# Five shared tiles ahead of the sorted ones and seven behind, two row buffers, and a router that stands elsewhere in the last round

## The chip, the core and the metric

The kernel runs on one core of a Trainium2 chip. The metric is the time of the device in microseconds for one execution; lower is better. The core's engines are TensorE (PE, matrix products and transposes), VectorE (DVE), ScalarE (ACT), GpSimd (POOL) and SyncE (SP, which here only issues transfers). Each engine works through its own list of instructions in order; engines wait for one another by semaphores.

## What is computed

One early-fusion block on 32 images of 3 x 64 x 64 with 32 text tokens each. It makes 16 image tokens per image, joins them with the text (48 tokens per sequence, 1536 in all, width 256), adds sparse attention and then a feed-forward part with a shared expert and two of eight routed experts for each token:

```python
h = tok(x, ln1_w, W, ln2_w)                       # patches, layernorm, 768 -> 256, layernorm, position
h = concatenate([h, txt], axis=1)                 # (32, 48, 256)
h = h + attn(layernorm(h), ...)                   # 16 heads of 16; all 48 keys fit the 64 of top_k
xf = layernorm(h).reshape(1536, 256)
shared = gelu(xf @ shared_w1 + shared_b1) @ shared_w2 + shared_b2          # 256 -> 1024 -> 256
sel_w, sel_idx = top_k(softmax(xf @ router_w + router_b), 2)
sel_w = sel_w / (sum(sel_w) + 1e-9)
out = h + shared + sum over e of combine[:, e] * (gelu(xf @ exp_w1[e] + b1[e]) @ exp_w2[e] + b2[e])
```

## The kernel before

**Attention.** Four rounds (`ROUNDS`), each of 8 images, 384 tokens, three tiles of 128 rows. A round has four units u = 0..3, and unit n = 4 i + u goes through all engines: `scores(n)` on PE, `shift(n)` on DVE (bias, maximum, subtraction), `exps(n)` on ACT, `denominators(n)` on DVE, `multiply(n)` on POOL, `transpose_probs(n)` on PE, `put(n)` on ACT, `attend(n)` on PE, `heads_out(n)` on ACT. The order of each engine is written out by hand, and other work is placed between the units: the output projection of the round before (`output`, L1297), its residual and layernorm (`residual`, `tail_spread`, `tail_root` on POOL, `tail_normalise`), the transposes of the result (`transpose_xf`) and the router.

**Router.** For round i: `route(i)` on PE, `router_logits(i)` on DVE, `router_exp(i)` on ACT (L691), `choose(i)` on DVE (L908: softmax, the two best, `cnt`), `gates(i)` (L929), `rank(i)` on PE (L1330: how many rows of each expert come before each row), `slots(i)` on DVE (L937: the row each token goes to), and `scatter(i, ...)` on POOL (L506), which writes the rows to `rows` in memory with indirect transfers, six for a round, 24 in all. After round 3 come `totals` on PE and `places` and `tables` on DVE, which say which expert each sorted tile needs (`need`, `row_i`).

**Tiles.** The feed-forward part goes through `ALL_TILES` = 43 tiles of 128 rows: `FIRST` = 6 shared tiles, then 31 sorted tiles (each of one expert, `SLOT_TILES`), then the other 6 shared tiles. SP loads the rows of tile t into the one buffer `xs` (`load`, L350) and stores y of sorted tiles (`store`, L356). PE does, for each t, `layer1(t)` (12 products of 128 x 512, in two banks), `x_transpose(t + 1)` (L1468), `layer2(t - 2)` (24 products), `h_transpose(t - 1)` (8 transposes). From tile `FIRST` on this is a loop of six tiles a turn that reads `need` from memory by register. Every fp32 operand is split into a high and a low part (`x_hi`, `x_lo`, `h_hi`, `h_lo`; POOL does it for the weights, `split_layer`, into `ring`). DVE does `bias1(t)`, `x_evac(t + 1)`, the output of tile t - 2 and `h_evac(t - 1)`; ACT does `x_evac(t + 1)`, `h_evac(t - 1)` and `gelu(t)`, with a table load ahead of gelu and another ahead of the copy that follows.

**End.** When all sorted y are stored, POOL gathers two rows of `ys` for every token (24 indirect transfers, L597, `home_i` from `homes` on DVE), in a ring of 8 buffers, and DVE adds them to `h` with their gates (`combine`, L1125) in the order of `GROUPS` (L256): group b is combined when the b-th of the last shared tiles is added (`add_shared`, L1192). SP stores each tile of the output.

The hand-over between attention and tiles is the list behind `last = ROUNDS - 1` on each engine. On SP:

```python
for n in range(4):
    load(FIRST + n, rows_t, sorted_row(n))
with sp.Fori(4, SLOT_TILES) as n:
    load(FIRST + n, rows_t, sorted_row(n))
    store(n - 4)
```

Of the kernel before, what the change touches and what calls it, by code (L numbers as in the profile page):

```python
# [15 lines left out]
P = 128  # L16
# [33 lines left out]
FIRST = 6  # L50
# [41 lines left out]
def program(nc, a, out):  # L92
    ctx = ExitStack()
    with ctx:
# [100 lines left out]
        xs = sb("xs", [P, D])  # L195
        raw = sb("raw", [P, SPLIT])

        with ExitStack() as middle:
# [33 lines left out]
            "xs_loaded", "x_tr", "x_high", "x_put", "l1", "hp_ready", "gelu", "h_tr", "ht_hi", "ht_put", "l2", "y_ready",  # L232
# [23 lines left out]
        GROUPS = ([0], [1, 2], [3, 4], [5, 6, 7], [8, 9], [10, 11])  # L256
# [41 lines left out]
        def _(sp):  # L298
# [51 lines left out]
            def load(t, table, row, first=False):  # L350

                if not first:
                    sp.wait_ge(S["x_tr"], t)
                sp.dma_start(xs[:], table[bass.ds(row, 1)].rearrange("o p d -> (o p) d")).then_inc(S["xs_loaded"], 16)
# [15 lines left out]
            load(0, own_t, 0, first=True)  # L370
            with sp.Fori(1, FIRST) as t:
                load(t, own_t, t)
            for i in range(2, ROUNDS):
                store_round(i)

            sp.wait_ge(S["tables_ready"], 1)
            sp.wait_ge(S["scattered"], 16 * TOP * TILES)
            for n in range(4):
                load(FIRST + n, rows_t, sorted_row(n))
            with sp.Fori(4, SLOT_TILES) as n:  # L380
                load(FIRST + n, rows_t, sorted_row(n))
                store(n - 4)
            sp.wait_ge(S["xf_stored"], 16 * ROUNDS)
            for n in range(4):
                load(SORTED + n, own_t, FIRST + n)
                store(SLOT_TILES - 4 + n)
            for n in range(4, TILES - FIRST):
                load(SORTED + n, own_t, FIRST + n)
# [7 lines left out]
        def _(pool):  # L396
# [166 lines left out]
            scatter(1, 0, 2)  # L563
            tail_root(last)
            scatter(1, 2, EACH)
# [37 lines left out]
        def _(act):  # L603
# [102 lines left out]
            for i in range(ROUNDS):  # L706
                before, after = i > 0, i + 1 < ROUNDS
                for u in range(UNITS):
# [10 lines left out]
                    if i > 1 and u == (1 if after else 0):  # L719
                        router_exp(i - 2)  # L720
# [39 lines left out]
            x_evac(1)  # L760
            gelu(0)
            router_exp(ROUNDS - 1)
# [11 lines left out]
        def _(dve):  # L774
# [200 lines left out]
            for i in range(ROUNDS):  # L975
                before, after = i > 0, i + 1 < ROUNDS
                for u in range(UNITS):
# [167 lines left out]
            tail_spread(last)  # L1145
            tail_normalise(last)
# [8 lines left out]
            bias1(1)  # L1155
            slots(last)
            x_evac(2)
# [60 lines left out]
        def _(pe):  # L1218
# [206 lines left out]
            for i in range(ROUNDS):  # L1425
                before, after = i > 0, i + 1 < ROUNDS
                for u in range(UNITS):
# [40 lines left out]
            def x_transpose(t, first=False):  # L1468
                pe.wait_ge(S["xs_loaded"], 16 * (t + 1))
# [4 lines left out]
                for k in range(KD):  # L1474
                    last = t_.transpose(ps[:, 5, P * k:P * (k + 1)], xs[:, P * k:P * (k + 1)], ident[:])  # L1475
# [51 lines left out]
            last = ROUNDS - 1  # L1527
            for n in range(R_TILES):
                output(last, n)
            x_transpose(0, first=True)  # L1530
# [106 lines left out]
```

## Time and profile before

| | |
|---|---|
| median of 3 runs | 500.25 us (499.7 to 504.09) |
| the profiled execution's own time | 499.97 us |
| its span, first to last instruction | 498.0 us |
| PE busy | 436.2 us (88%), 5020 matmuls |
| weight loads of PE | 375.7 us (75%) |
| DVE / ACT / POOL busy | 281.1 / 282.5 / 266.9 us |
| mean granted clock of PE | 0.941 of full speed |
| chain that ended last | PE 63%, issue 10%, POOL 9%, DVE 8%, DMA 6%, ACT 2% |

The page also has the span in 40 slices of 12.45 us:

```profile
PE   2585878897987776999999999999999999999992
PEclk9797999797797797999999999999999999999998
```

Each digit is the busy share of a slice in tenths, 9 being 90% or more; PEclk is the clock granted to PE in tenths of full speed. Attention fills about the first 14 slices and the tiles those from the 17th on. Times of instructions are counted from the start of the span. A wait is shown in brackets behind the instruction that stood idle before it, with what released it; "issue" is a wait for nothing that the profile shows.

### The profile page before, as it was taken

The numbers are of one execution on the slowest core, as the hardware profiler recorded it, in microseconds if no ns is written. First come the engines' busy times: TensorE is split into PE (matmuls) and PEld (weight loads), VectorE is DVE, ScalarE is ACT, GpSimd is POOL, SyncE is SP. The second block draws the span as 40 slices with busy tenths as digits, with TensorE's granted clock in tenths as the row PEclk, the third lists the DMA queues.
The fourth block names the chain that finished last, engine by engine and source line by source line (L and its number), as shares of the span: only waits on it lengthen the run. The fifth ranks groups of instructions, "written<-read, shape, count | busy, mean of one in ns | idle before, by whom it ended". The sixth has DMA issues, their size and how long they took to land.

```text
span 498.0 us, 14970 instructions
## 1 busy us (share of the span) xinstructions
PE 436.2 (88%) x5020; PEld 375.7 (75%) x5021; DVE 281.1 (56%) x744; ACT 282.5 (57%) x477; POOL 266.9 (54%) x284
## 2 busy tenths in 40 slices
PE   2585878897987776999999999999999999999992
PEld 2454657576766665998989888898889999999982
DVE  4608457596486576866545445455444554546774
ACT  1121453444343245487667777787767877777850
POOL 5206334356063485898679798687972460001771
PEclk9797999797797797999999999999999999999998
DMA  8405634353251036444364643646544121111443
GB/s 256 154 3 198 225 110 142 117 173 119 92 197 37 22 107 221 145 132 141 125 203 146 202 168 129 222 109 225 168 127 144 67 42 42 42 37 47 131 143 107
DMA packets 41850, 64.95 MB, mean 130 GB/s; under 512 B 4753, under 2 KB 33041, under 8 KB 41809
## 3 DMA queue, kind: packets, MB, share of 16 engines
q0 software_dynamic: 9664, 33.82, 21.1%
q1 hardware_dynamic: 30720, 30.03, 18.5%
q10 hardware_dynamic: 1424, 0.51, 0.5%
q8 instruction: 30, 0.49, 0.4%
q14 instruction: 12, 0.09, 0.1%
HBM read 41.41 MB, written 22.94 MB: 129 GB/s over the span
## 4 chain that ended last, share of the span: by engine, by line
PE 63%; issue 10%; POOL 9%; DVE 8%; DMA 6%; ACT 2%; POOLq 0%; SPq 0%; DVEq 0%; ACTq 0%
PE ps L1484 40%; PE ps L1513 6%; POOL raw L597 4%; DMA xs<-rows 4%; PE ps L1278 4%; PE ps L1244 2%; PE ps L1293 2%; PE ps L1372 2%; PE ps L1475 2%; POOL rows L513 1%; DVE lg L863 1%; PE ps L1403 1%; PE ps L1310 1%; POOL pr L494 1%; DMA raw<-ys,home_i 1%
## 5 line engine op out<-in xcount | busy, mean ns | idle before, releaser
L1484 PE MATMUL ps<-ring,h_hi 128*128 (+1 forms) x672 | 131.3, 288 | 2.3 <-issue 2.2
L1484 PE MATMUL ps<-ring,x_hi 128*128 (+1 forms) x344 | 121.1, 413 | 3.5 <-DVE x_lo L1078 2.0
L1484 PEld LDWEIGHTS ps<-ring,h_hi 128*128 128x128 f32 x672 | 106.1, 188 | 3.6 <-issue 3.5
L428 POOL TENSOR_TENSOR ring<-raw,ring 128x1024 fp32r<-128x1024 f32 x40 | 95.8, 2394 | 3.0
L1484 PE MATMUL ps<-ring,h_lo 128*128 (+1 forms) x336 | 94.6, 282 | 0.0
L742 ACT CAST h_hi<-ps 128x512 fp32r<-128x512 f32 x84 | 45.2, 590 | 70.5 <-PE ps L1513 70.4
L1088 DVE TENSOR_TENSOR hp<-ps,b1s 128x512 f32<-128x512 f32 x86 | 55.3, 685 | 46.3 <-PE ps L1484 44.7
L1484 PEld LDWEIGHTS ps<-ring,x_hi 128*128 128x128 f32 x344 | 66.2, 193 | 18.0 <-issue 3.8
L1484 PE MATMUL ps<-ring,x_lo 128*128 (+1 forms) x172 | 69.2, 402 | 0.0
L1484 PEld LDWEIGHTS ps<-ring,h_lo 128*128 128x128 f32 x336 | 63.8, 190 | 0.0
L1096 DVE TENSOR_TENSOR h_lo<-ps,h_hi 128x512 fp32r<-128x512 f32 x84 | 54.0, 684 | 16.5 <-ACT h_hi L742 16.4
L751 ACT ACT_TABLE_LOAD x42 | 53.9, 1283 | 0.7
L597 POOL DMA_INDIRECT raw<-ys,home_i x24 | 23.2, 967 | 57.2 <-DVE home_i L1037 50.2
L736 ACT ACT_TABLE_LOAD x41 | 52.6, 1283 | 0.7
L751 ACT ACTIVATE hg<-hp 128x512 f32<-128x512 f32 x86 | 49.7, 624 | 1.1 <-DVE hp L1088 0.6
L1513 PE MATMUL ps<-ident,hg 128*128 128x128 f32 x344 | 44.6, 273 | 0.0
L423 POOL TENSOR_SCALAR ring<-raw 128x1024 fp32r<-128x1024 f32 x40 | 42.2, 1054 | 0.6
L1513 PEld LDWEIGHTS ps<-ident,hg 128*128 128x128 f32 x344 | 38.6, 140 | 0.4 <-issue 0.4
L1484 PEld LDWEIGHTS ps<-ring,x_lo 128*128 128x128 f32 x172 | 33.4, 194 | 6.3
L1103 DVE TENSOR_TENSOR y<-ps,b2s 128x256 f32<-128x256 f32 x37 | 15.7, 425 | 35.6 <-PE ps L1484 35.6
L1078 DVE TENSOR_TENSOR x_lo<-ps,x_hi 128x256 fp32r<-128x256 f32 x43 | 18.2, 423 | 26.3 <-ACT x_hi L736 26.1
L513 POOL DMA_INDIRECT rows<-xf,slot_i x24 | 25.4, 1059 | 10.7 <-issue 10.7
(148 smaller groups left out, 604.8 us busy)
## 6 DMA issues: line engine op xcount, KB each, us to landing
raw<-in_exp_w POOLq DMA_DIRECT2D x16, 1024.0 KB, 6.0
rows<-zero SPq DMA_DIRECT2D x24, 512.0 KB, 4.2
raw<-in_shared_w POOLq DMA_DIRECT2D x4, 1024.0 KB, 6.1
b1s<-in_exp_b POOLq DMA_DIRECT2D x8, 512.0 KB, 7.2
xs<-rows SPq DMA_DIRECT2D x31, 128.0 KB
ys<-y SPq DMA_DIRECT2D x31, 128.0 KB, 1.7
px<-in_patches SPq DMA_DIRECT2D x4, 384.0 KB, 6.2
own<-xf SPq DMA_DIRECT2D x4, 384.0 KB, 4.0
```

What stands on the lines that cost most here:

```text
L423: g.tensor_scalar(dst(0), piece, 1.0, 0.0, ALU.mult, ALU.add).then_inc(S["w_hi"], 1)
L428: g.tensor_tensor(dst(SPLIT), piece, dst(0).bitcast(F32), ALU.subtract).then_inc(S["w_lo"], 1)
L513: g.indirect_dma_start(rows, bass.IndirectOffsetOnAxis(slot_i[:, c, j:j + 1], 0), xf[:, j, :], None).then_inc(S["scattered"], 16)
L597: g.indirect_dma_start(yr[:, n % YR_BUFS, c, :], None, ys, bass.IndirectOffsetOnAxis(home_i[:, c, j:j + 1], 0))\
L736: s.copy(x_hi[:].rearrange("p k c -> p (k c)"), ps[:, 5, 0:KD * P]).then_inc(S["x_high"], 1)
L742: s.copy(hidden(t)[0][:, 4 * n:4 * n + 4].rearrange("p k c -> p (k c)"), ps[:, 2 + n, :])\
L751: s.activation(hg[:, 512 * n:512 * (n + 1)], hp[:, 512 * n:512 * (n + 1)], ACT.Gelu)\
L1088: e.tensor_tensor(hp[:, 512 * n:512 * (n + 1)], ps[:, n, :], b1s[:, bass.ds(s_, 1), 512 * n:512 * (n + 1)] .rearrange("p o f -> p (o f)"), ...
L1096: e.tensor_tensor(lo[:, 4 * n:4 * n + 4].rearrange("p k c -> p (k c)"), ps[:, 2 + n, :], hi[:, 4 * n:4 * n + 4].rearrange("p k c -> p (k c ...
L1278: last = t_.matmul(side("Q", w, R_TOK), w_t[:, w, k, P * k_out:P * (k_out + 1)], xn_t[:, k, :, 0:SEQ], start=k == 0, stop=k == KD - 1)
L1484: ins = t_.matmul(dst, x_part[:, k, :], w_part, start=(k, c) == (0, 0), stop=(k, c) == (chunks - 1, 2))
L1513: last = t_.transpose(ps[:, 2 + n, P * k:P * (k + 1)], hg[:, c:c + P], ident[:])
```

## The change

`FIRST` becomes 5, so that five shared tiles stand ahead of the 31 sorted ones and seven behind. `xs` gets two buffers, each with its own semaphore; the load of tile t waits until tile t - 2 has been transposed, and SP keeps five loads ahead of the stores where it kept four. The loop on PE still starts at tile 6 and has six turns; tile 5, the first sorted one, is written out ahead of it.

In the last attention round the router of round 1 and `slots(0)` stand at unit 1 behind `shift(14)` (they stood at unit 0), `choose(1)` at unit 3 (unit 1), and `gates(1)` behind the last `tail_spread`. `output(2, 0)` and `output(2, 1)` stand ahead of `attend` of unit 1 and `output(2, 2)` behind unit 2 (all three stood behind unit 2); `rank(1)` stands behind the last unit. POOL's first four scatters stand behind the last `multiply`, and the scatters of round 1 all behind the last `tail_root`. In the hand-over `rank(2)` stands ahead of `layer1(1)`, `x_transpose(2)` behind `totals`, `x_evac(2)` on DVE ahead of `slots(3)`, and ACT's last `router_exp` ahead of its first `gelu`. `GROUPS` has seven groups, the first of them empty.

```diff
-FIRST = 6
+FIRST = 5
-        xs = sb("xs", [P, D])
+        xs = sb("xs", [P, 2, D])
-        GROUPS = ([0], [1, 2], [3, 4], [5, 6, 7], [8, 9], [10, 11])
+        GROUPS = ([], [0, 1], [2, 3, 4], [5, 6, 7], [8, 9], [10], [11])
@@ SP
-            def load(t, table, row, first=False):
-                if not first:
-                    sp.wait_ge(S["x_tr"], t)
-                sp.dma_start(xs[:], table[bass.ds(row, 1)].rearrange("o p d -> (o p) d")).then_inc(S["xs_loaded"], 16)
+            def load(t, b, table, row):
+                reach(sp, S["x_tr"], t - 1)
+                sp.dma_start(xs[:, b], table[bass.ds(row, 1)].rearrange("o p d -> (o p) d"))\
+                    .then_inc((S["xs0_loaded"], S["xs1_loaded"])[b], 16)
-            load(0, own_t, 0, first=True)
-            with sp.Fori(1, FIRST) as t:
-                load(t, own_t, t)
+            for t in range(FIRST):
+                load(t, t % 2, own_t, t)
             for i in range(2, ROUNDS):
                 store_round(i)
+            AHEAD = 5
             sp.wait_ge(S["tables_ready"], 1)
             sp.wait_ge(S["scattered"], 16 * TOP * TILES)
-            for n in range(4):
-                load(FIRST + n, rows_t, sorted_row(n))
-            with sp.Fori(4, SLOT_TILES) as n:
-                load(FIRST + n, rows_t, sorted_row(n))
-                store(n - 4)
+            for n in range(AHEAD):
+                load(FIRST + n, (FIRST + n) % 2, rows_t, sorted_row(n))
+            with sp.Fori(0, (SLOT_TILES - AHEAD) // 2) as pair:
+                for c in range(2):
+                    n = 2 * pair + AHEAD + c
+                    load(FIRST + n, (FIRST + AHEAD + c) % 2, rows_t, sorted_row(n))
+                    store(n - AHEAD)
@@ POOL
             multiply(UNITS * last + 1)
-            scatter(0, 0, 2)
             multiply(UNITS * last + 2)
-            scatter(0, 2, 4)
             multiply(UNITS * last + 3)
+            scatter(0, 0, 4)
             tail_root(last - 1)
             scatter(0, 4, EACH)
             for n in range(R_TILES):
                 keep(last - 1, n)
-            scatter(1, 0, 2)
             tail_root(last)
-            scatter(1, 2, EACH)
+            scatter(1, 0, EACH)
@@ ACT
-                    if i > 1 and u == (1 if after else 0):
+                    if i > 1 and u == 1:
                         router_exp(i - 2)
             x_evac(1)
+            router_exp(ROUNDS - 1)
             gelu(0)
-            router_exp(ROUNDS - 1)
@@ DVE
-                    if i > 1 and u == (1 if after else 0):
+                    if i > 1 and u == 1:
                         router_logits(i - 2)
-                    if not after and u == 0:
+                    if not after and u == 1:
                         slots(0)
-                    if i > 1 and u == (2 if after else 1):
+                    if i > 1 and u == (2 if after else 3):
                         choose(i - 2)
-                        gates(i - 2)
+                        if after:
+                            gates(i - 2)
             tail_spread(last)
+            gates(last - 2)
             tail_normalise(last)
             bias1(1)
+            x_evac(2)
             slots(last)
-            x_evac(2)
             h_evac(0)
@@ PE
+                    if not after and u == 1:
+                        output(i - 1, 0)
+                        output(i - 1, 1)
                     attend(n)
-                    if not after and u == 2:
-                        pe.wait_ge(S["logits"], n + 1)
-                        rank(1)
-                    if before and u == (1 if after else 2):
+                    if before and after and u == 1:
                         for m in range(R_TILES):
                             output(i - 1, m)
+                    if not after and u == 2:
+                        output(i - 1, 2)
-            def x_transpose(t, first=False):
-                pe.wait_ge(S["xs_loaded"], 16 * (t + 1))
+            def x_transpose(t, b, turn, first=False):
+                pe.wait_ge((S["xs0_loaded"], S["xs1_loaded"])[b], 16 * (turn + 1))
             last = ROUNDS - 1
+            pe.wait_ge(S["logits"], UNITS * ROUNDS)
+            rank(last - 2)
             for n in range(R_TILES):
                 output(last, n)
@@ after transpose_xf(last, ...)
-            x_transpose(1)
+            x_transpose(1, 1, 0)
             route(last)
+            rank(last - 1)
             layer1(1, need_of(1))
-            rank(last - 1)
-            x_transpose(2)
-            h_transpose(0)
             rank(last)
             totals()
+            x_transpose(2, 0, 1)
+            h_transpose(0)
             pe.wait_ge(S["rank_read"], last)
-            for t in range(2, FIRST):
+            for t in range(2, FIRST + 1):
+                if t == FIRST:
+                    pe.wait_ge(S["tables_ready"], 1)
                 layer1(t, need_of(t))
-                x_transpose(t + 1)
+                x_transpose(t + 1, (t + 1) % 2, (t + 1) // 2)
                 layer2(t - 2)
                 h_transpose(t - 1)
-            pe.wait_ge(S["tables_ready"], 1)
-            with pe.Fori(0, (ALL_TILES - 1 - FIRST) // TURN) as turn:
-                first_t = TURN * turn + FIRST
+            with pe.Fori(0, (ALL_TILES - 2 - FIRST) // TURN) as turn:
+                first_t = TURN * turn + FIRST + 1
```

## Rows read from the trace of the kernel before

**Rows 1.** Timeline of DVE, last attention round: start, us, line, operation, [idle before <- releaser].

```profile
153.39 0.18 DVE L900 TENSOR_TENSOR g_lg<-ps,rb 128x24 f32<-128x24 f32 x1 [5.36 <-PE ps L1355]
```

**Rows 2.** Timeline of ACT: the exponential of unit 13, the router's last one.

```profile
150.48 0.53 ACT L664 ACTIVATE lg<-lg 128x384 f32<-128x384 f32 x1
...
187.30 0.22 ACT L693 ACTIVATE g_exp<-g_lg 128x24 f32<-128x24 f32 x1
```

**Rows 3.** Timeline of POOL: probabilities of unit 13, first and last of twelve scatters.

```profile
155.69 1.11 POOL L494 TENSOR_TENSOR pr<-lg,rs 128x64 f32<-128x64 f32 x3 [7.30 <-DVE rs L874]
...
192.86 1.04 POOL L513 DMA_INDIRECT rows<-xf,slot_i  x1 [4.35 <-issue]
...
206.90 2.35 POOL L513 DMA_INDIRECT rows<-xf,slot_i  x1 [0.30 <-issue]
```

**Rows 4.** Busy time by stretch: length; PE, PEld, DVE, ACT, POOL; clock; DMA; GB/s.

```profile
160.00:170.00 10.00, 8.01 (x158) 6.46 (x153) 4.24 (x19) 2.51 (x7) 4.29 (x8) 0.53 0.12 43
```

**Rows 5.** Timeline of DVE in the hand-over: slots(2), places, then bias1(2).

```profile
191.19 0.18 DVE L940 TENSOR_TENSOR where<-ps,base 128x24 f32<-128x24 f32 x1 [3.66 <-PE ps L1340]
...
197.63 0.15 DVE L1013 COPY n_e<-ps 128x8 f32<-128x8 f32 x1
...
202.88 1.29 DVE L1088 TENSOR_TENSOR hp<-ps,b1s 128x512 f32<-128x512 f32 x2
```

**Rows 6.** The chain that ended last, in time: layer1(2), a row load.

```profile
196.78 4.51 PE ps L1484 x12
...
250.04 6.92 DMA xs<-rows
```

**Rows 7.** Timeline of PE's weight loads: x_transpose of tiles 10, 11 and 12.

```profile
249.27 0.37 PEld L1475 LDWEIGHTS ps<-ident,xs 128*128 128x128 f32 x2
...
257.00 0.20 PEld L1475 LDWEIGHTS ps<-ident,xs 128*128 128x128 f32 x2 [1.01 <-DMA xs<-rows]
...
263.65 0.37 PEld L1475 LDWEIGHTS ps<-ident,xs 128*128 128x128 f32 x2
```

**Rows 8.** Waits of PE's weight loads, 200 to 478 us: total, times, longest.

```profile
PEld ps L1484 <- issue: 2.9, 4, 1.0
PEld ps L1475 <- DMA xs<-rows: 2.9, 5, 1.0
```

**Rows 9.** The chain that ended last, in time: first gather, last landing.

```profile
457.74 1.06 POOL raw L597
...
487.02 4.89 DMA raw<-ys,home_i
```

**Rows 10.** Timelines of PE and DVE at the end.

```profile
488.36 0.27 PE L1484 MATMUL ps<-ring,h_hi 128*128 x1
...
489.03 0.42 DVE L1192 TENSOR_TENSOR h<-ps,h 128x256 f32<-128x256 f32 x1
...
491.94 1.01 DVE L1125 SCALAR_TENSOR_TENSOR h<-raw,gate,h 128x256 f32<-128x256 f32 x2 [1.46 <-DMA raw<-ys,home_i]
```

**Rows 11.** Timeline of PE in the last attention round.

```profile
154.54 0.37 PE L1403 MATMUL ps<-p_t,v 48*32 48x48 f32 x22 [0.64 <-issue]
...
158.31 1.80 PE L1372 MATMUL ps<-k_t,qx 32*32 32x16 f32 x96
160.04 1.02 PE L1403 MATMUL ps<-p_t,v 48*32 48x48 f32 x64
162.49 1.53 PE L1383 MATMUL ps<-ident,pr 128*112 128x128 f32 x6 [1.42 <-POOL pr L494]
...
165.72 4.60 PE L1310 MATMUL ps<-w_t,o_t 128*128 128x256 f32 x12
...
173.21 2.83 PE L1310 MATMUL ps<-w_t,o_t 128*128 128x256 f32 x12 [0.75 <-ACT o_t L683]
```

**Rows 12.** Waits of SP's queue, 100 to 240 us.

```profile
SPq L377 <- DMA rows<-xf,slot_i: 1.0, 1, 1.0
```

**Rows 13.** The page's DMA issues: count, size, median us to landing.

```profile
ys<-y SPq DMA_DIRECT2D x31, 128.0 KB, 1.7
```

More of the change, by code:

```diff
@@ L231, in program @@
             "xf_stored", "rank_mm", "rank_read", "count_mm", "cnt_ready", "slots_ready", "tables_ready", "homes_ready", "scattered", "w1_ready", "w2_ready",
-            "xs_loaded", "x_tr", "x_high", "x_put", "l1", "hp_ready", "gelu", "h_tr", "ht_hi", "ht_put", "l2", "y_ready",
+            "xs0_loaded", "xs1_loaded", "x_tr", "x_high", "x_put", "l1", "hp_ready", "gelu", "h_tr", "ht_hi", "ht_put", "l2", "y_ready",
             "y_stored", *(f"yr{b}_loaded" for b in range(YR_BUFS)),
@@ L369, in _ @@
             sp.wait_ge(S["xf_stored"], 16 * 2)
-            load(0, own_t, 0, first=True)
-            with sp.Fori(1, FIRST) as t:
-                load(t, own_t, t)
+            for t in range(FIRST):
+                load(t, t % 2, own_t, t)
             for i in range(2, ROUNDS):
                 store_round(i)
+            AHEAD = 5
             sp.wait_ge(S["tables_ready"], 1)
             sp.wait_ge(S["scattered"], 16 * TOP * TILES)
-            for n in range(4):
-                load(FIRST + n, rows_t, sorted_row(n))
-            with sp.Fori(4, SLOT_TILES) as n:
-                load(FIRST + n, rows_t, sorted_row(n))
-                store(n - 4)
-            sp.wait_ge(S["xf_stored"], 16 * ROUNDS)
[L384 to L388, printed above, removed]
+            for n in range(AHEAD):
+                load(FIRST + n, (FIRST + n) % 2, rows_t, sorted_row(n))
+            assert (SLOT_TILES - AHEAD) % 2 == 0
+            with sp.Fori(0, (SLOT_TILES - AHEAD) // 2) as pair:
[3 more added lines that the diff above has]
+                    store(n - AHEAD)
+            sp.wait_ge(S["xf_stored"], 16 * ROUNDS)
+            for n in range(TILES - FIRST):
+                load(SORTED + n, (SORTED + n) % 2, own_t, FIRST + n)
+                if n < AHEAD:
+                    store(SLOT_TILES - AHEAD + n)
             for n, j in enumerate(COMBINED):
@@ L1474, in x_transpose @@
                 for k in range(KD):
-                    last = t_.transpose(ps[:, 5, P * k:P * (k + 1)], xs[:, P * k:P * (k + 1)], ident[:])
+                    last = t_.transpose(ps[:, 5, P * k:P * (k + 1)], xs[:, b, P * k:P * (k + 1)], ident[:])
                 last.then_inc(S["x_tr"], 1)
@@ L1527, in _ @@
             last = ROUNDS - 1
+            pe.wait_ge(S["logits"], UNITS * ROUNDS)
+            rank(last - 2)
             for n in range(R_TILES):
                 output(last, n)
-            x_transpose(0, first=True)
+            x_transpose(0, 0, 0, first=True)
             for n in range(R_TILES):
@@ L1537, in _ @@
                 transpose_xf(last, n)
-            x_transpose(1)
+            x_transpose(1, 1, 0)
             route(last)
+            rank(last - 1)
             layer1(1, need_of(1))
-            rank(last - 1)
-            x_transpose(2)
-            h_transpose(0)
             rank(last)
             totals()
+            x_transpose(2, 0, 1)
+            h_transpose(0)
             pe.wait_ge(S["rank_read"], last)
-            for t in range(2, FIRST):
+            for t in range(2, FIRST + 1):
+                if t == FIRST:
+                    pe.wait_ge(S["tables_ready"], 1)
                 layer1(t, need_of(t))
-                x_transpose(t + 1)
+                x_transpose(t + 1, (t + 1) % 2, (t + 1) // 2)
                 layer2(t - 2)
                 h_transpose(t - 1)
-            pe.wait_ge(S["tables_ready"], 1)
             TURN = 6
-            assert (ALL_TILES - 1 - FIRST) % TURN == 0
-            with pe.Fori(0, (ALL_TILES - 1 - FIRST) // TURN) as turn:
-                first_t = TURN * turn + FIRST
+            assert (ALL_TILES - 2 - FIRST) % TURN == 0
+            with pe.Fori(0, (ALL_TILES - 2 - FIRST) // TURN) as turn:
+                first_t = TURN * turn + FIRST + 1
                 at_t = {0: need_of(first_t)}
@@ L1563, in _ @@
                         at_t[c + 1] = need_of(t + 1)
-                    x_transpose(t + 1)
+                    x_transpose(t + 1, (FIRST + c) % 2, TURN // 2 * turn + (FIRST + 2 + c) // 2)
                     layer2(t - 2, at_t.get(c - 2))
```

## Prediction

> **What bounds the kernel now.** I read the span table of the page first, then the chain of waits, then the timelines of the stretches where the chain leaves TensorE (PE). The slice table shows PE at nine tenths from slice 17 to the end, so there are three places where time can go.
>
> *The hand-over from attention to the tiles, 150 to 205 us.* In the last attention round (i = 3) VectorE (DVE) stands in front of `router_logits(1)` for 5.36 us until PE has done the router's matmuls [rows 1]. The exponentials of unit 13 are ready at about 151.0 us [rows 2], but their denominators stand behind it, and GpSimd (POOL) waits 7.30 us for them [rows 3]. Meanwhile the clock granted to PE falls to a mean of 0.53 [rows 4], so it spends part of this stretch at 1.2 GHz and not 2.4. Later DVE waits 3.66 us for `rank(2)`, which PE issues behind `layer1(1)` [rows 5], and `choose(3)`, the third `rank` and `x_evac(2)` all stand behind that wait. So `layer1(2)` starts at 196.78 [rows 6].
>
> *The steady tiles.* One tile is 6.77 us of PE (two of them with a wait in one take 14.38 between weight loads 249.27 and 263.65) [rows 7]. PE is full there: nothing of ACT, DVE or POOL counts. What counts are five waits for `xs`, 2.9 us in all [rows 8], and 2.9 us in four waits of "issue", the longest 1.0, at the head of a turn of the loop of six tiles [rows 8].
>
> *The tail.* Once the last sorted y is stored, 24 gathers of 1.25 us run one behind the other from 457.74 to 487.96, the last landing at 491.91 [rows 9]. PE finishes at 488.63, DVE adds the last tile at 489.03 and then waits for that landing [rows 10].
>
> **Part 1: last round.** The edit moves `router_logits(1)` and `slots(0)` behind `shift(14)`, `choose(1)` behind unit 15, and `output(2, 0..1)` ahead of `attend(13)`. New order from the end of `attend(12)` at 154.91 [rows 11]: denominators of 13 follow the exponential at 151.0, so POOL's `pr` is ready by about 153.3 and PE never waits for it. PE then runs back to back; at the low clock that is transposes 0.9 (still fast), `scores(15)` 1.80, two thirds of `output(2)` 3.07, `attend(13)` 1.02, which ends at 161.7 against 161.06: no gain yet, since two outputs came in front. Then transposes(14) 1.53, 0.8 for ScalarE's (ACT) copy, `attend(14)` 1.0, the last output 1.53, transposes(15) 1.53, copy 0.6, `attend(15)` 1.0, ACT's write of the heads 0.7 [rows 11]: 170.4. Old: `output(3)` starts at 173.21 [rows 11], so it starts 2.8 us earlier. It then took 2.83 at the full clock where the one before took 4.60. If the clock is still low for half of it, 0.9 is lost again: gain 1.9. With the clock up throughout, each of the terms shrinks to some six tenths and the gain is limited by POOL, whose four scatters (1.28 each) [rows 3] now stand ahead of `tail_root(2)`: 4.2. I take 2.4, near the low end, since the rows show the low clock in just this stretch [rows 4]. `choose(1)` (about 2.1) lies beside multiply(15) to attend(15); `gates(1)` (0.8) beside POOL's root of round 3. The scatters moved past `multiply(14)` and `(15)` free those; `scatter(1, ...)` moved behind `tail_root(3)` frees that.
>
> **Part 2: `rank(2)` ahead of `layer1(1)`, exponential ahead of gelu.** `choose(2)` ends 0.3 us before the x that `layer1(1)` waits for, so PE's new wait costs nothing. DVE's 3.66 us go [rows 5]. Undone on the way: one early bias add. In old coordinates `slots(2)` runs at 187.5, `choose(3)` 188.4 to 190.6, bias, `x_evac(2)` at 192.5, `layer1(2)` at 192.6 instead of 196.78, 4.2 earlier. But `slots(3)`, `places`, `tables` and `gates` remain on DVE behind it: they took 197.63 to 202.88 [rows 5], and now, with two `h_evac` halves in front, end at about 200.0; bias and x then release `layer1(3)` at 201.6 against 205.0. Gain kept: 3.4. That is what is late next. The exponential, now ahead of gelu, ends about 187.1 instead of 187.52 [rows 2] in the same coordinates, and two table loads fall away; gelu(0) moves 3.5 later, to 189.5, still 2 us before PE transposes it. Price zero, since ACT isn't on the path.
>
> **Part 3: five tiles in front.** The first sorted tile comes one tile (6.77) sooner. It needs the scatters landed, its row loaded, and w1. Before: twelve scatters start at 192.86, the last is issued at 206.90 [rows 3], and SyncE (SP) sees them landed about 1.0 us into its wait [rows 12], some 210.9; POOL's split ends 7.2 after the scatters. After: POOL finds the slots ready (its wait for them was 4.35 us) [rows 3] and the twelve start near 188.5, so they land at 206.5 at the latest and w1 is ready at 212.1. PE needs that row at `x_transpose(5)`: before at 214.4 (249.27 is tile 10, less five tiles and one wait of 1.0) [rows 7], now 5.8 earlier, 208.6; and w1 at `layer1(5)`, 4.1 later, 212.7. A load takes between 1.7, as a y store of the same size [rows 13], and 6.92 [rows 6]. With 1.7 to 2.5 it is there within 0.4 us of need; with 6.92 PE waits some 4.4 to 4.8. I take 0.2, because no weight load is issued in these microseconds (the split that frees `raw` is later), and keep both ends.
>
> **Part 4: two row buffers.** A load is now issued one tile earlier, with 13.5 us to land instead of 6.7; the longest seen is 6.92 [rows 6]. The five waits go. Not all of their 2.9 us is time: the 1.01 us wait cost 14.38 − 2 × 6.77 = 0.84 [rows 7], so 2.9 − 5 × 0.17 = 2.0. SP still alternates load and store, and the store's y is ready in the same iteration as before (AHEAD is 5 where it was 4), so nothing queues behind it. SP's two stores of `xf` rounds 2 and 3, queued behind the last front load, go out some 20 us earlier, beside the weight loads; nobody waits for them before the last seven tiles. The waits at the turn heads stay: six turns as before. Two rules speak against this part. The Trainium skill, DMA: Bandwidth & Descriptors, "Issuing engines are not separate DMA queues", says that all DMAs interleave on the same 16 engines; by it alone the loads stay slow behind the weights and the 2.0 would not come. The Trainium skill, Runtime: NRT & Kernel Launch, "Instruction fetch mechanics", says that a taken branch can stall for the fetch; by it all six turns could wait as four did, near +1.6. The trace agrees with both that such waits exist.
>
> **Part 5: seven tiles behind.** The sorted tiles end one tile earlier against PE's end. The gathers start and land 6.77 sooner: 485.1, well before PE's 488.63 [rows 9, 10]. The end is then PE's: last add 489.03 to 489.45, two rows of the last combine 1.0, to 490.5, where it was 492.95 [rows 10]. Gain 2.4. The groups of two, three, three, two, one and one tiles fit before it, since the gathers are ahead of each. The other 37 tiles are the same.
>
> **Sum.** 2.4 + 3.4 + 2.0 + 2.4 − 0.2 = 10.0. The profiled execution took 499.97 (span 498.0), 0.3 under the median of 500.25: 499.97 − 10.0 = 490.0.
>
> **The rivals.**
> - *The first sorted tile waits* (for its row, or w1): up to 4.4 us as above, for example 494.0. For it: the slack is about 0.3 us in my own sum. Against: POOL starts its scatters 4.4 us earlier. Chance 0.18.
> - *Clock stays up and turns wait less*: 4.2 for 2.4 in part 1, `layer1(2)`, 4.51 now [rows 6], at about the 3.2 that is left of a tile beside 2.9 of `layer2` and the transposes (partly hidden by DVE), and up to 2.9 of turn waits [rows 8]: together 4 us more, 486.0. Chance 0.12.
> - *The row loads wait as before*, behind the weights: 492.0. For it the 6.92 us landing, against it that this is under 13.5. Chance 0.05.
> - *The hand-over gains nothing*, because the two outputs ahead of `attend(13)` hold back ACT's exponential of unit 15 and the low clock lasts: only 2.0 + 2.4 and a little, 495.5. Chance 0.06.
> - *Slower:* the tile loop. `x_transpose` now waits on one of two semaphores at a computed value, 37 times, and each load must pass SP's queue before its turn. If that puts a gap of g on every tile, 37 g stands against 10.0: it decides from 0.27 us a tile; at 0.4 the time is 504.8. Against it: PE is never short of issued work in a steady tile now. Chance 0.04.
>
> **How the numbers follow.** My forecast has 0.55, its own range 487.5 to 492.5. The range 485.0 to 495.0 takes in the first three rivals, and leaves out the last two and some of the edges. One per cent, about what a measurement of this kernel can tell from no change, is 495.25: faster 0.85, same 0.11, slower 0.04.
>
> **What would show it.** Right: no `xs` wait over 0.1 us in the tiles; a DVE wait before `where` under 1 us; layer1(2) near 190; `layer1(5)` near 212 with no wait for row or w1; the last DVE rows ending about 10 us sooner and released by PE, not by a gather. Wrong: a gap on PE before the first sorted `x_transpose`, tiles of over 6.8 us, a last add that waits for `raw`, or an `output(3)` that starts after 172.

## The result and the profile after

The changed kernel takes 482.85 us (median of four runs, 479.74 to 488.49) where the kernel before, run beside it, takes 500.77. The ratio is 0.9611, 95% interval 0.9513 to 0.9708. A second series of six runs (e9 below) gave 481.46 against 498.4, ratio 0.9683, 0.9645 to 0.9722. The ratios are taken over the runs in the undisturbed state alone, since some executions of every kernel fall into a slower one, so they need not be the quotient of the medians. The gain is 17.9 and 16.9 us by the medians and 19.5 and 15.8 by the ratios, where 10 were forecast; the time lies below the range of the prediction.

The execution that was profiled is the slowest of the four, 488.49 us: its first 150 us, which the change doesn't touch, took 4.2 us more than those of before. So stretches are compared here, not totals. The page's head and clock line (as in front, tenths of full speed in 40 slices):

```profile
span 486.7 us, 14808 instructions
PE 435.4 (89%) x5020; PEld 376.1 (77%) x5021; DVE 277.0 (57%) x743; ACT 171.6 (35%) x394; POOL 267.7 (55%) x284
PEclk9877799989599897999999999999999999999998
PE 78%; DVE 11%; issue 5%; ACT 3%; POOL 1%; DMA 1%; DVEq 0%; ACTq 0%; POOLq 0%
```

PE is now 78% of the chain that ended last (63% before), POOL 1% (9%), DMA 1% (6%). ACT does 111 us less, 83 instructions fewer; none of it can be told as time, as e3 and e12 show.

The stretches below run from one named start to the next on PE's weight loads: transposes of unit 12, `layer1(0)`, `layer1(3)`, `x_transpose(4)`, `x_transpose(42)`, the end of the span. From `layer1(3)` to `x_transpose(4)` it is 2.7 us in every kernel, and left out. "Low" is the time at the lower clock (1.2 GHz) between the transposes of unit 12 and `layer1(0)`, from the granted clock.

| kernel | start of unit 12 | to layer1(0) | to layer1(3) | tiles, x_transpose 4 to 42 | to the end | low |
|---|---|---|---|---|---|---|
| before | 149.9 | 27.3 | 27.7 | 262.4 | 27.9 | 13.7 |
| changed | 154.1 | 23.1 | 24.6 | 257.6 | 24.5 | 3.4 |
| e9, changed again | 148.9 | 22.2 | 24.8 | 257.7 | 23.9 | 0 |
| e1, two row buffers alone | 147.8 | 28.1 | 28.5 | 258.2 | 27.7 | 13.6 |
| e2, loads one transpose later | 146.9 | 22.6 | 25.8 | 260.6 | 24.4 | 3.4 |
| e3, exponential first, alone | 147.0 | 27.1 | 27.7 | 262.0 | 27.2 | 13.7 |
| e4, reads of `need` moved | 145.1 | 27.3 | 27.7 | 265.1 | 28.8 | 13.7 |
| e5, last round alone | 147.6 | 24.1 | 28.8 | 261.7 | 28.3 | 6.8 |
| e6, outputs late | 147.9 | 22.3 | 24.8 | 257.5 | 24.0 | 0 |
| e7, hand-over alone | 153.1 | 27.6 | 24.8 | 262.4 | 27.8 | 13.7 |
| e8, six tiles in front | 145.4 | 22.8 | 24.8 | 258.5 | 28.3 | 3.4 |
| e10, tables late | 147.6 | 22.2 | 22.8 | 259.4 | 23.9 | 0 |
| e11, tables and outputs late | 150.9 | 23.9 | 22.8 | 259.1 | 23.9 | 10.2 |
| e12, exponential back | 150.7 | 22.6 | 24.8 | 257.6 | 24.0 | 3.4 |

The first column is noise of unchanged work, 145 to 154 us; it sits in every total. From the start of unit 12 on, the changed kernel gains 4.3 + 3.1 + 4.8 + 3.4 = 15.6 us in its first profile and 5.1 + 2.9 + 4.7 + 4.0 = 16.7 in its second.

**Last round.** Busy time from unit 12's transposes to `layer1(0)`: stretch, length, PE, PEld, DVE, ACT, POOL, then the mean granted clock. Of before:

```profile
149.90:177.20 27.30, 21.16 (x527) 17.44 (x526) 15.98 (x75) 8.62 (x26) 11.69 (x19) 0.75 0.11 36
```

Of the changed kernel:

```profile
154.10:177.20 23.10, 18.46 (x527) 15.25 (x527) 15.28 (x71) 7.88 (x25) 10.33 (x16) 0.93 0.15 49
```

Rows of its timelines of ACT, POOL and PE that answer to [rows 3, 11]: the last write of heads but one, the last probabilities, `output(3)`:

```profile
165.34 0.57 ACT L683 ACTIVATE o_t<-ps,vcols 128x64 f32<-128x64 f32 x2 [4.13 <-PE ps L1405]
...
167.49 1.11 POOL L496 TENSOR_TENSOR pr<-lg,rs 128x64 f32<-128x64 f32 x3 [4.85 <-DVE rs L874]
...
172.00 2.83 PE L1312 MATMUL ps<-w_t,o_t 128*128 128x256 f32 x12 [0.52 <-ACT o_t L683]
```

The clock is 0.93 where it was 0.75. Of the 4.2 us less, the same 527 matmuls account for 2.7 (21.16 to 18.46) and PE's idle time for 1.5. The two outputs do hold ACT back by 4.13 us, and POOL's probabilities of unit 15 wait 4.85.

**Hand-over.** DVE, against [rows 5]: slots(2), slots(3), n_e, and the bias of tile 3:

```profile
187.35 0.18 DVE L940 TENSOR_TENSOR where<-ps,base 128x24 f32<-128x24 f32 x1
...
192.76 0.17 DVE L940 TENSOR_TENSOR where<-ps,base 128x24 f32<-128x24 f32 x1
...
194.74 0.15 DVE L1014 COPY n_e<-ps 128x8 f32<-128x8 f32 x1
...
200.11 1.29 DVE L1089 TENSOR_TENSOR hp<-ps,b1s 128x512 f32<-128x512 f32 x2
```

The 3.66 us wait is gone; the tables run on to 200 us, and PE waits for what stands behind them:

```profile
201.81 0.19 PEld L1488 LDWEIGHTS ps<-ring,x_hi 128*128 128x128 f32 x1 [1.93 <-issue]
```

**Tiles.** All waits of PE's weight loads from 190 to 470 us (total, times, longest), against [rows 8]:

```profile
PEld ps L1488 <- issue: 2.8, 3, 1.9
PEld ps L1488 <- DVE where L940: 0.5, 1, 0.5
PEld ps L1337 <- issue: 0.3, 1, 0.3
```

No wait for a row is left, nor the four waits of "issue" (0.96, 0.84, 0.32 and 0.81 us): of those shown here, 1.93 is the one at tile 3 above, 0.41 and 0.44 stand at 269.98 and 466.68.

**End.** First gather, the last rows of DVE, SP's last store, against [rows 9, 10]:

```profile
443.07 1.07 POOL L597 DMA_INDIRECT raw<-ys,home_i  x1 [50.09 <-DVE home_i L1038]
...
481.50 0.42 DVE L1194 TENSOR_TENSOR h<-ps,h 128x256 f32<-128x256 f32 x1 [1.55 <-PE ps L1488]
481.96 1.01 DVE L1126 SCALAR_TENSOR_TENSOR h<-raw,gate,h 128x256 f32<-128x256 f32 x2
...
482.99 0.54 SPq L393 DMA_DIRECT2D out<-h  x1
```

The last add waits for PE, and the combine behind it for nothing.

### The profile page after: what moved, and what is told of

Read it like the earlier page. It is cut to its first block, busy times and chain, and to the rows that moved or that the text cites. A ratio compares the mean times of both kernels' runs of the same rounds, so it can differ in the third digit from the quotient of the medians.

```text
span 486.7 us, 14808 instructions
## 1 busy us (share of the span) xinstructions
PE 435.4 (89%) x5020; PEld 376.1 (77%) x5021; DVE 277.0 (57%) x743; ACT 171.6 (35%) x394; POOL 267.7 (55%) x284
## 4 chain that ended last, share of the span: by engine, by line
PE 78%; DVE 11%; issue 5%; ACT 3%; POOL 1%; DMA 1%; DVEq 0%; ACTq 0%; POOLq 0%
PE ps L1488 47%; PE ps L1517 7%; PE ps L1280 4%; PE ps L1295 3%; PE ps L1374 3%; PE ps L1246 3%; PE ps L1312 2%; PE ps L1405 2%; PE ps L1479 2%; PE ps L1357 2%; PE ps L1385 2%; DVE lg L863 1%; DVE h L1126 1%; DVE h_lo L1097 1%; DMA px<-in_patches 1%
## 5 line engine op out<-in xcount | busy, mean ns | idle before, releaser
L1089 DVE TENSOR_TENSOR hp<-ps,b1s 128x512 f32<-128x512 f32 x86 | 57.7, 690 | 29.5 <-ACT hg L751 24.2
L736 ACT CAST x_hi<-ps 128x256 fp32r<-128x256 f32 x43 | 16.1, 374 | 62.1 <-PE ps L1479 60.8
L496 POOL TENSOR_TENSOR pr<-lg,rs 128x64 f32<-128x64 f32 (+2 forms) x48 | 18.3, 409 | 26.9 <-DVE rs L874 26.9
L462 POOL TENSOR_TENSOR t_rstd<-t_ve,half 128x1 f32<-128x1 f32 x8 | 4.5, 557 | 48.2 <-DVE t_ve L785 48.2
L1280 PE MATMUL ps<-xn_t,w_t 128*128 128x384 f32 x64 | 29.2, 608 | 0.2 <-ACT qx L641 0.2
```

The lines of the kernel that those rows point to most:

```text
L496: g.tensor_tensor(pr[:, n % 2, t, :, 0:w], third(lg, n, t), rs[:, n % 2, t].unsqueeze(2).broadcast_to([P, QUAD, w]), ALU.mult)\
L736: s.copy(x_hi[:].rearrange("p k c -> p (k c)"), ps[:, 5, 0:KD * P]).then_inc(S["x_high"], 1)
L1089: e.tensor_tensor(hp[:, 512 * n:512 * (n + 1)], ps[:, n, :], b1s[:, bass.ds(s_, 1), 512 * n:512 * (n + 1)] .rearrange("p o f -> p (o f)"), ...
L1280: last = t_.matmul(side("Q", w, R_TOK), w_t[:, w, k, P * k_out:P * (k_out + 1)], xn_t[:, k, :, 0:SEQ], start=k == 0, stop=k == KD - 1)
```

## The experiments

The edits are cut to their core. A ratio is against the kernel before, run beside it on the same chip, with its 95% interval. Experiments stood in three groups on three chips (e1 to e4, e5 to e8, e9 to e12), so times of different groups are compared by their ratios or stretches.

### Two row buffers alone (e1) and taken back (e2)

Onto the kernel before, in e1: two buffers of `xs` and five loads ahead, FIRST still 6.

```diff
+        xs = sb("xs", [P, 2, D])
+                reach(sp, S["x_tr"], t - 1)
+                sp.dma_start(xs[:, b], table[bass.ds(row, 1)]...)
+            AHEAD = 5
```

> The kernel before with the two row buffers alone (six tiles in front, the old router and the old groups). Theory A: a late row costs twice in the tile loop, once as the wait for xs (2.0 us in all) and once because PE's sequencer, held at that wait, reads the expert's number from need only afterwards, which shows as the 'issue' waits ahead of layer2 of the turn's second tile (3.05 us in all). Both go: 5.0 us, about 495.7, and the weight loads of PE between tiles 3 and 42 are 39 x 6.77 = 264.0 us apart where they were 269.15. Rival B (the recorded prediction): only the xs waits go, 2.0 us, about 498.7, and the issue waits stay.

Onto the changed kernel, in e2: a load waits for the transpose right before it, as with one buffer.

```diff
-                reach(sp, S["x_tr"], t - 1)
+                reach(sp, S["x_tr"], t)
-            AHEAD = 5
+            AHEAD = 4
```

> The changed kernel with its rows loaded one tile later, when the tile before has been transposed, as a single buffer has it, and four loads ahead of the stores; the rest of the change stays. Theory A: the xs waits and the issue waits of the second tile in a turn come back, about +5 us against the changed kernel, some 486 to 488. Rival B: only xs waits, +2 us. Rival C: since POOL's table of work has moved against PE's, the waits need not fall where they did: 0 to +5.

e1: 495.2 us, ratio 0.9952 (0.9918 to 0.9986). Its profile shows tiles of 258.2 us, 4.2 less than before, and this is all that PE's weight loads wait for from 200 to 470 us:

```profile
PEld ps L1486 <- issue: 1.3, 2, 1.0
```

e2: 485.36, ratio 0.975 (0.9693 to 0.9806), tiles 260.6, 2.9 more than in e9, with both kinds of wait back:

```profile
PEld ps L1490 <- issue: 2.4, 3, 0.9
PEld ps L1481 <- DMA xs<-rows: 1.4, 3, 0.6
```

Of the three "issue" waits of e2 two, 0.77 at 260.80 and 0.91 at 343.83, stand right behind a read of `need` in the first tile of a turn; the third is of another kind, which tile 9 shows below (DVE's add of 2.35 us at 209.00):

```profile
212.62 0.19 PEld L1490 LDWEIGHTS ps<-ring,h_hi 128*128 128x128 f32 x1 [0.76 <-issue]
```

So the late loads bring "issue" waits with them, which are not a cost of every turn. (Outside the tiles e2 loses 1.0 us ahead of `layer1(3)`, where PE waits 3.22 us for the row of tile 3. The median of e1 fell by less than its tiles; 1.5 us of its profile went the other way between the transposes of unit 12 and `layer1(3)`, which e1 does not touch.)

### The reads of `need` at the head of a turn (e4)

Where does an "issue" wait of 1 us come from? The trace of before has PE's row wait at 277.58, then records of line 1494 (`need_of`: a load of 0.30 us into a register, then register operations) until `layer2` starts at 278.62:

```profile
277.58 0.20 PEld L1475 LDWEIGHTS ps<-ident,xs 128*128 128x128 f32 x2 [0.44 <-DMA xs<-rows]
278.62 0.19 PEld L1484 LDWEIGHTS ps<-ring,h_hi 128*128 128x128 f32 x1 [0.84 <-issue]
```

That read belongs to `layer2` of a turn's second tile. In the tiles from the third on the register is there already; in the first tile, and in most turns in the second, the read runs under cover. The trace shows when: PE's sequencer, which hands instructions to the array ahead of time, starts the read at 400.8 and 441.5 where the transposes ahead of `layer2` start at 402.32 and 442.96, 1.5 us sooner, and no wait follows. In the exposed cases it starts at 277.7 and 361.1, 0.1 us behind the transposes, and at 319.2, only 0.25 ahead of them (wait of 0.32); in e2 both are 0.1 behind. In three of these five the transposes themselves had waited for a row. For the other two (319.45 before, 259.69 in e2) the profile shows no wait of the array, and that a row came just in time there is not shown. e4 moves all three reads to the head of the turn:

```diff
-                at_t = {0: need_of(first_t)}
+                at_t = {c: need_of(first_t + c) for c in (-2, -1, 0)}
```

> The kernel before with one buffer, but PE reads need for all of a turn's first tiles at the head of the turn, so that no read stands between x_transpose and layer2 in its first two tiles. Theory A: the issue waits ahead of layer2 (0.96 us at most, 3.05 in all) go and the xs waits stay: -3 us, about 497.5, unless the three reads at the head of a turn show a wait of their own there. Rival: the issue waits are weights that arrive late (POOL says so to PE within 0.3 us of them); then they stay and the time stays at 500.

e4: 501.78, ratio 1.0088 (1.0047 to 1.0129): slower. Tiles 265.1.

```profile
PEld ps L1484 <- issue: 6.5, 6, 1.1
PEld ps L1475 <- DMA xs<-rows: 1.7, 3, 0.7
```

The four old waits are gone and six new ones of 1.1 us stand at the six turn heads: the wait goes where the reads go. The branch is at the turn heads as well, so e4 by itself does not tell three reads from three reads behind a branch. But in the kernel before the same six branches with one read show no wait, and its waits stand a tile later: the branch alone is not the cause. (The wait in tile 9 is not of this kind; why it is gone here stands below.)

### The exponential ahead of gelu, alone (e3) and taken back (e12)

```diff
+            router_exp(ROUNDS - 1)
             gelu(0)
-            router_exp(ROUNDS - 1)
```

> The kernel before with only ACT's last router exponential put ahead of the first gelu. The 83 table loads of the tile loop (1.28 us each, 106 us of ACT) should vanish as they did in the changed kernel. Theory A: ACT is not on the path in a steady tile, so 0 to -1 us (499.5 to 500.5), a tile stays 6.77 us. Rival D: the table loads were what the changed kernel gained by beyond the forecast, -4 to -6 us.

> The changed kernel with the last router exponential behind the first gelu again, so that the 83 table loads of 1.28 us come back in the tiles. Theory A: 0 to +0.5 us, a tile stays 6.77. Rival D: now that no row load is late, ACT is nearer to the path than in e3, and the table loads show as waits of layer2 or h_transpose: +2 or more.

e3: 499.64, ratio 0.9961 (0.991 to 1.0011). e12, the changed kernel with this edit undone: 482.63, ratio 0.9701 (0.9659 to 0.9743), against 481.46 and 0.9683 with it in the same series; its tiles are 257.6 as in the changed kernel. The edit is worth nothing that can be told here (the interval of e3 takes in 1, those of e12 and e9 overlap), though it takes 83 table loads out of ACT (last section).

### The last round alone (e5) and its outputs put late (e6)

e5 puts the whole last round of the change onto the kernel before; e6 takes the two early outputs out of the changed kernel:

```diff
-                    if not after and u == 1:
-                        output(i - 1, 0)
-                        output(i - 1, 1)
                     if not after and u == 2:
-                        output(i - 1, 2)
+                        for m in range(R_TILES):
+                            output(i - 1, m)
```

> The kernel before with only the edits of the last attention round (router logits and slots(0) behind shift(14), choose(1) behind unit 15, two outputs ahead of attend(13), rank(1) last, the scatters behind the last multiply). From the first transposes of unit 12 to the start of output(3) the kernel before takes 23.28 us and the changed one 17.84. Theory E: all of that is this part, and the granted clock stays at 2.4 GHz for more of it since PE works in one piece: 17.8 here, time about 495. The recorded forecast: 20.5, time about 497.5.

> The changed kernel with all three output projections of round 2 behind unit 2, as before; the rest of the change stays. Theory E: the two projections ahead of attend(13) are what keeps the clock up; without them there the stretch from unit 12 to output(3) has the low clock for some 10 us more and takes 20 us or more where it took 17.84. Rival F: the clock follows from POOL's 7 us wait being gone, not from where the projections stand: the low clock stays short and the stretch takes 17 to 18 us.

e5: 497.19, ratio 0.9942 (0.9882 to 1.0002); 3.2 us off the last round, of which 1.0 is lost again up to `layer1(3)`, where DVE still waits 3.81 us for `rank(2)`. e6: 481.81, ratio 0.9726 (0.9626 to 0.9826). In e6's profile the clock never fell in the last round, as in e9, and at that same clock the two need 22.3 and 22.2 us: where the outputs stand makes no difference of time in these two profiles. What ACT and POOL lose by the early outputs ([4.13] and [4.85] above; `output(3)` to `layer1(0)` takes 5.2 us against 4.0 in e6) PE gets back, since it has work while they run.

### The hand-over alone (e7) and its next wait (e10, e11)

e7, onto the kernel before:

```diff
+            rank(last - 1)
             layer1(1, need_of(1))
-            x_transpose(2)
-            h_transpose(0)
-            rank(last - 1)
             rank(last)
             totals()
+            x_transpose(2)
+            h_transpose(0)
```

and `x_evac(2)` ahead of `slots(last)`.

> The kernel before with only the order of the hand-over changed (rank(2) ahead of layer1(1), x_transpose(2) and h_transpose(0) behind totals, x_evac(2) ahead of slots(3) on DVE); gelu still stands ahead of the last exponential. From layer1(1) to layer1(3) the kernel before takes 18.73 us and the changed one 15.91. Theory: all of it is this order, 15.9 here, time about 497.5; the place of the exponential adds nothing. Rival: choose(3) waits for the exponential behind gelu, and half of it is lost: 17.

e7: 496.51, ratio 0.9947 (0.9904 to 0.9991); `layer1(0)` to `layer1(3)` takes 24.8 us where it took 27.7. This is the term of the hand-over, without any other part: 2.9.

e10 goes after what is late next, DVE's tables ahead of the bias of tile 3; e11 does the same with e6's late outputs.

```diff
-            tables()
-            gates(last)
             bias1(2)
             x_evac(3)
+            tables()
             shared_out(0, h[:, 0, :])
             h_evac(1)
+            gates(last)
```

> The changed kernel with DVE's bias1(2) and x_evac(3) ahead of tables, and gates(3) behind h_evac(1). layer1(3) waits 1.97 us for them in the changed kernel. Theory: that wait goes and nothing takes its place, since the first sorted row and its weights come 1.5 us or more ahead of need: -1.9 us. Rival: tables, now later, hold back the row load of the first sorted tile, or layer2(1) waits for h_evac(1): -0.5 to 0.

> As e10, and all three projections of round 2 behind unit 2. From e6 these cost the changed kernel 0.75 us where they stand, since they hold back attend(13), with it ACT's exponential of unit 15, and so the scatters and the root behind it on POOL. Theory: the two gains add, -2.7 us against the changed kernel, some 479. Rival: the first sorted tile then waits for its weights, -1.5.

e10: 480.55, ratio 0.9669 (0.962 to 0.9719); e11: 482.85, ratio 0.9737 (0.9687 to 0.9787). The 1.96 us of e9 at `layer1(3)` go, but tile 5, the first sorted one, now comes 2 us earlier, ahead of its row:

```profile
203.59 0.20 PEld L1479 LDWEIGHTS ps<-ident,xs 128*128 128x128 f32 x2 [1.17 <-DMA xs<-rows]
```

Of the 2.0 us won, 1.7 are given back in the tiles, 1.4 of them at this wait. e10 is the lowest of all medians, but it can't be told from the changed kernel. e11 did not gain what was expected of the late outputs; its last round ran 10.2 us at the low clock where e10's ran none.

### Six tiles in front (e8) and the changed kernel again (e9)

e8 is the changed kernel with the old division and groups.

```diff
-FIRST = 5
+FIRST = 6
-        GROUPS = ([], [0, 1], [2, 3, 4], [5, 6, 7], [8, 9], [10], [11])
+        GROUPS = ([0], [1, 2], [3, 4], [5, 6, 7], [8, 9], [10, 11])
```

> The changed kernel with six shared tiles in front and six behind (the old groups), the rest of the change kept. From the transpose of tile 42 to the end the kernel before takes 27.9 us, the changed one 24.5. Theory: the whole difference is the gathers that now end before PE, so this one takes 27.9 again, and nothing else moves: the changed kernel plus 3.4 us, about 483.5 to 486. Rival: the seventh tile behind also moves POOL's work against PE's, so a wait shows in the tiles (over 0.5 us) as well.

> The changed kernel once more, beside the next three. From the start of unit 12 to the last instruction its first profile takes 332.5 us; by the theory that this part is set by order alone and only the low clock ahead of unit 12 moves between executions, it takes 329 to 334 again, and the time is 478 to 486.

e8: 484.98, ratio 0.9757 (0.9652 to 0.9862); e9: 481.46, ratio 0.9683 on another chip. The intervals overlap, so the stretches decide. The end costs 28.3 us against 23.9, and the tiles 0.8 more. DVE's last rows in e8 and in e9:

```profile
472.42 0.42 DVE L1194 TENSOR_TENSOR h<-ps,h 128x256 f32<-128x256 f32 x1
472.87 1.01 DVE L1126 SCALAR_TENSOR_TENSOR h<-raw,gate,h 128x256 f32<-128x256 f32 x2
476.39 1.01 DVE L1126 SCALAR_TENSOR_TENSOR h<-raw,gate,h 128x256 f32<-128x256 f32 x2 [2.52 <-DMA raw<-ys,home_i]
```

```profile
475.01 0.42 DVE L1194 TENSOR_TENSOR h<-ps,h 128x256 f32<-128x256 f32 x1 [1.30 <-PE ps L1488]
475.47 1.00 DVE L1126 SCALAR_TENSOR_TENSOR h<-raw,gate,h 128x256 f32<-128x256 f32 x2
```

With six in front the faster kernel waits longer for its last gather, 2.52 us (1.46 before, [rows 10]); with five it waits for PE.

## Why the prediction was wrong, step by step

All four gains came in the places named, and the loss didn't. The ways were those named too, but for 2.8 us in the tiles and for the clock in the last round. Three terms were sized too small, part 4 by 2.9 and part 1 by 1.9 to 2.7 us, part 5 by 1.0 to 1.6.

**Part 4, forecast 2.0, less 0.2 for part 3; measured 4.7 to 4.8 in the tiles, the largest miss.** The step that failed is "The waits at the turn heads stay: six turns as before". There were no waits at the turn heads. Laid out tile by tile, the 262.4 us of before are 38 × 6.77 = 257.3 and 5.1 of excess: 2.3 in the five tiles with a row wait (forecast 2.0), 1.8 in three tiles behind a read of `need`, 1.0 in tile 9. The "issue" waits stand behind `x_transpose` of tiles 8, 14, 20 and 26, none at a turn head. A read is exposed where PE's sequencer has lost its lead over the array; where the cause can be seen it is a late row just before, or in e4 two more reads. It then costs up to 0.7 us (the 1.04 from the transposes to `layer2` less the 0.34 of an undisturbed tile). e1 removed row waits and exposed reads together, e2 brought both back, e4 moved the reads and the waits moved with them. The rows to see it were there: 277.58 waits for a row and 278.62 for "issue", 1.04 us apart, and so again at 361.00 and 362.01. I had read the two groups of [rows 8] as two causes. The rival "turns wait less" had this at 2.9 us with a chance of 0.12, but for no reason that could be worked out. Its own terms, 1.8 for the clock, 1.3 for `layer1(2)` and 2.9, are 6.0 if they come whole and not the 4 it took; that would have been 484.0.

The rule on branches (the Trainium skill, Runtime: NRT & Kernel Launch, "Instruction fetch mechanics") by which all six turns could stall did not come to bear: the changed kernel takes the same six branches and shows no wait at one. The prediction's remark that the trace agrees with it rests on the same misreading of the four waits. The rule on queues (the Trainium skill, DMA: Bandwidth & Descriptors, "Issuing engines are not separate DMA queues") was no objection either: loads may share the engines with the weights, but one issued 13.5 us ahead had landed: the landings take 1.9 to 6.7 us in the changed kernel, at a median of 2.1.

The third piece, tile 9, is another mechanism. It stands in this tile in before, e1, e3 and e8, 1.0 to 1.1 us each time. Before, DVE's add for the fifth shared tile and POOL's operation beside it:

```profile
232.23 2.37 DVE L1111 TENSOR_TENSOR h<-h,y 128x256 f32 x1
...
231.92 2.39 POOL L428 TENSOR_TENSOR ring<-raw,ring 128x1024 fp32r<-128x1024 f32 x1
```

The add, 0.42 us elsewhere, lasts until POOL's ends; `h_lo` behind it is ready at 235.8, and PE goes on at 236.06 after 0.96 us. In e8 the same pair is 2.49 beside 2.41, at 220.26 and 220.06. The Trainium skill, SBUF — State Buffer, "Who interferes with whom", has a lock on a port that the two engines share; these rows agree with it. Such an add stands in every profile, and what it costs goes with how long POOL's operation holds it: 2.37 to 2.49 us in the four kernels above, with waits of PE of 0.96 to 1.08; 2.32 in e7 and 2.35 in e2, two tiles sooner, with 0.72 and 0.76; 1.95 in e5 with 0.35; 1.6 or less in the changed kernel, e4, e6 and e9 to e12, with none. So it is a matter of where the two meet, and the number of tiles in front does not settle it: e2 has five and the wait, e4 six and no wait. That the changed kernel was spared this 1.0 us was luck as far as the prediction goes.

**Part 1, forecast 2.4; measured 4.3 to 5.1.** "I take 2.4, near the low end, since the rows show the low clock in just this stretch" is the step: the clock of before was carried over into a changed order. (Before, it falls at about 155.7, 0.7 us into PE's idle time behind `attend(12)`, and rises at 169.3.) In the old order every profile has 13.6 or 13.7 us at 1.2 GHz here (before, e1, e3, e4, e7). With the change it was 0 or 3.4 in six of six (changed, e2, e8, e9, e10, e12) and the 4.2 that the prediction named for a clock that stays up was reached and, in e9, passed. Less low clock and less idle time trade against each other: e11, with 10.2 us low, still gains 3.4, of which 3.1 is idle time (its PE is busy for 20.8 us, almost as before), e9 with none low gains 5.1, of which 4.0 is busy time. From these two the slope is 1.7 us for 10.2 us low (1.6 from e6 and e11, which have the same last round), so at the 13.7 of before the gain would be some 2.8 (an estimate): near the 2.4. What was wrong is the clock. Why the clock stays up stays open, and so does which part of the new order does it: the early outputs don't decide it (e6 has 0 low, e11 with the same order 10.2), and e5, with all of the order, has 6.8. That the two outputs ahead of `attend(13)` hold back ACT was named as a rival at 0.06; the wait is real, but e6 against e9 shows no price for it.

**Part 2, forecast 3.4; measured 2.9 to 3.1, in e7 alone 2.9.** Right, the wait that comes next (DVE's tables) included. `layer1(2)` starts at 193.07, less the 4.2 of the first stretch 188.9 where "near 190" stood.

**Part 3, forecast a loss of 0.2; none.** POOL's last scatter instruction ends at 206.49, and SP, which waits until all have landed, issues the first sorted row at 208.98; less the 4.2 that is 204.8 for the landing, where "206.5 at the latest" stood. PE takes it up at 211.26 without a wait. So the row had at most 2.3 us. The slack was as small as said, which e10 shows from the other side: 2 us sooner, and 1.4 of them go in a wait for the row.

**Part 5, forecast 2.4; measured 3.4 and 4.0.** PE ends it, as said. From `x_transpose(42)` to DVE's last row it is 2.1 less (22.9 to 20.8), and 2.7 in e9. The rest was not in the sum at all: from DVE's last row to the end of the span it is 3.7 where it was 5.0, the time of the last store. Before, that store is issued at 492.98 and follows three others within 5 us:

```profile
488.22 2.84 SPq L391 DMA_DIRECT2D out<-h  x3
...
492.98 0.54 SPq L391 DMA_DIRECT2D out<-h  x1
```

In the changed kernel it is two within 5 us (478.4 and 479.97, then 482.99). Whether the number of stores in flight is the cause was not tested.

**Do the parts add up?** By their ratios: e1 2.4, e3 1.9, e5 2.9, e7 2.6, and e8 less e9 3.7: 13.5 of the 15.8 to 19.5. The intervals of e3 and e5 take in no gain at all, so the parts are better told by the stretches: 4.2 (tiles, e1), 3.2 less 1.0 (e5), 2.9 (e7), and 4.4 and 0.8 (end and tiles, e8 against e9), 14.5 of 16.7. The 0.8 is tile 9, which e1 still has. The last round and the hand-over are worth more together, since e5 alone gives 1.0 back in the old hand-over, and its clock was low for 6.8 us.

## What to carry to other kernels

Lay a loop out turn by turn against its shortest turn before pricing its waits: a wait that the profile gives no releaser may hang on another wait just ahead, as here a register read showed once the sequencer had lost its lead, and both then go with one edit. Where a stretch runs at the low clock and its engine stands idle in it, a new order can change the clock as well; give both sums, and do not take the one at the old clock as the likelier. Before moving work ahead of the first user of late data, look for how much slack is left: 2 us gained at one tile were paid two tiles on.

## What the runs showed that was not expected

ACT before had 83 table loads in the tile loop, one ahead of every copy of x and of every gelu; the page of before groups them in two lines (count, busy us, mean ns, idle before):

```profile
L751 ACT ACT_TABLE_LOAD x42 | 53.9, 1283 | 0.7
L736 ACT ACT_TABLE_LOAD x41 | 52.6, 1283 | 0.7
```

With the exponential ahead of the first gelu there is one left:

```profile
L751 ACT ACT_TABLE_LOAD x1 | 1.3, 1283 | 0.0
```

So 106 us of ACT went with two swapped lines; e12 brought all of them back by swapping them again. The prediction counted two. In this kernel ACT had the room: tiles 257.6 us with and without them.

A read of a register from SBUF costs PE's stream up to 0.7 us when it is exposed, and three together 1.1; the load itself is 0.30 each time. And the unchanged first 150 us vary by 9 us from profile to profile, more than any single part of this change gives; the low clock in them is 34.1 us in the profile of before and 41.0 in that of the changed kernel, which starts unit 12 4.2 us later.
